# A two-layer decoder on one core: TensorE multiplies the identity by itself at four places of each pass

## The chip, the core and the metric

The kernel runs on one core of one Trainium2 chip. The metric is the device time of one execution in microseconds (us), smaller being better. The core's engines are TensorE (PE: matmuls and transpositions, each with a weight load of its own, PEld), VectorE (DVE), ScalarE (ACT), GpSimd (POOL) and SyncE (SP, which here issues the DMAs). The engines run their own instruction streams and wait for each other through semaphores. The trace also tells the clock that TensorE was granted: 1.00 is its upper level (2.4 GHz), 0.50 its lower one (1.2 GHz).

## What is computed

A batch of 32 sequences of 128 tokens with 128 features goes through two decoder layers. The first has causal attention with a distance bias, cross attention to 77 context keys and a mixture of 8 experts, 2 of which count for a token. The second has linear attention, a sampled cross attention and a spiking feed-forward. Each sublayer is added to its input and normalised:

```python
x = _layernorm(x + _L0_attn_ref(x, L0_attn_W_attn, L0_attn_b_attn, L0_attn_W_proj, L0_attn_b_proj, L0_attn_temperature), axis=-1)
x = _layernorm(x + _L0_xattn_ref(x, ctx_1024, ctx_1024, L0_xattn_Wq, L0_xattn_Wk, L0_xattn_Wv, L0_xattn_Wo, L0_xattn_bo), axis=-1)
x = _layernorm(x + _L0_ffn_ref(x, L0_ffn_gate_w, L0_ffn_fc_w, L0_ffn_proj_w), axis=-1)
x = _layernorm(x + _L1_attn_ref(x, L1_attn_w_qkv, L1_attn_w_proj, L1_attn_b_proj), axis=-1)
x = _layernorm(x + _L1_xattn_ref(ctx_1024, ctx_1024, x, mask_BxS2_if0, ...), axis=-1)
x = _layernorm(x + _L1_ffn_ref(x, L1_ffn_W_fc, L1_ffn_W_proj), axis=-1)
```

Nothing of the arithmetic of the output depends on the products that the change adds.

## The kernel before

The 32 sequences are worked in 8 groups of 4 (B = 4, 512 tokens). The work on a group has two halves. Half x is the first layer (`first` in each engine's block), half y the second (`second`). A software pipeline lays half y of one group beside half x of the next: a pass without a y half at the start, seven passes of a hardware loop with both halves, and a pass with a y half alone at the end. Within a pass the order is written out by hand: the list ORDER, made by `schedule()`, is walked by every engine, and each engine issues in this order what falls to it. So TensorE's own order is fixed, and what it waits for holds up all that is behind it.

The x half of a pass has these steps. "xT0" transposes the 4 input tiles (`transpose_x`, L451 to L455), after a wait for their DMA; "prep1" projects keys, queries and values from the transposed tiles and transposes the context. Then come 22 steps ("a1", i) of self attention over 16 chunks (4 sequences by 4 groups of 4 heads), software pipelined in `attention` (L475): at step i the scores S of chunk i (`ps<-KM,qT`), at i-4 the transposition PT of the probabilities (`ps<-early,Pq`, L493), and at i-5 the product PV with the values (`ps<-pt,VM`), four matmuls a chunk, and the output projection of a sequence at i = 11, 15, 19 and 21 (`ps<-early,oT`). Scores end at i = 15, so that steps 16 to 21 only drain. "kv2" projects the context, "xT1" transposes the normalised output (`ps<-early,xs`) after a wait for the first layer norm `ln_ready`, "prep2" makes the queries, and ("a2", i) is the cross attention, in the same pattern. "xT2" transposes the second normalised output after its wait, "gates" computes the gating logits, and ("m", 0 to 17) are the experts.

The y half lies between them. What matters here: after ("a1", 14) to ("a1", 18) stand four long strings of VectorE instructions ("place", with "scale5" before), after ("a1", 20) the transposition uT, after "kv2" the steps ("head", 0) and ("head", 1), after ("a2", 21) ("head", 15), after "xT2" ("head", 16). A head step is 5 rows of a spread matmul (`ps<-uT,pick`, 512 columns) and 12 small gathers (`ps<-tab,hit`, 32 columns).

`mm` (L448) is the helper that issues all matmuls but the transpositions. Products of PSUM live in 8 banks, whose turns are counted by `bank_free` and `product_read`. `ident` is the 128x128 identity in the tile `early`, in fp32. In the trace one fp32 matmul is two MATMUL records, one fp32 transposition is one.

Of the kernel before, what the change touches and what calls it, by code (L numbers as in the profile page):

```python
# [14 lines left out]
P = 128  # L15
# [17 lines left out]
EPS = 1e-5  # L33
VN = 3
VECTOR_ROW = range(2, H - 1)
START = (0, 0)
CHAIN = (55, 77)

# [136 lines left out]
def decoder(nc, a, out):  # L175
    NB = a["x"].shape[0]
    G = NB // B
    with ExitStack() as ctx:  # L178
# [17 lines left out]
        def bank_free(g, name):  # L196

            return turn(g, name, 1)
# [5 lines left out]
        def product_read(g, name):  # L204

            return turn(g, name, 2)

        def wr(name):

            return banks.written[banks.bank(name)]  # L210

        def em(name):

            return banks.emptied[banks.bank(name)]

        def ap(name):

            return ps[:, banks.bank(name), :]

        def run(eng, first, second):  # L220
# [7 lines left out]

            both(START, None)
            if G > 1:  # L230
# [15 lines left out]
        ident, w1_qkv, w1_o = e_["ident"], e_["w1_qkv"], e_["w1_o"]  # L246
# [38 lines left out]
        xT = sb("xT", [D, T])  # L285
# [115 lines left out]
        def _(sp):  # L401
# [25 lines left out]
            def first(g, step):  # L427
                if step == "load":
# [3 lines left out]
                    sp.dma_start(ctxin[:, :, :], src_c).then_inc(c_loaded.sem, 16)  # L432
                elif step == "prep1" and g is START:
                    sp.dma_start(bias1[:, :, :], a["c_bias1"]).then_inc(bias_loaded, 16)
# [10 lines left out]

        @block.tensor
        def _(pe):
            def mm(o, lhsT, rhs, start=True, stop=True):  # L448
                return pe.matmul(o, lhsT, rhs, start=start, stop=stop)  # L449

            def transpose_x(g, s, src):  # L451
                pe.wait_ge(em(("xT", s)), bank_free(g, ("xT", s)))
# [20 lines left out]
            def attention(g, s, i):  # L473
                nk = (P, NKEY)[s - 1]
                rows = (P, NKP)[s - 1]  # L475
                b = output_of(i)
                if b is not None:
                    pe.wait_ge(o_ready.sem, o_ready.at(g, (s - 1) * B + b + 1))
                    pe.wait_ge(em(("y", s, b)), bank_free(g, ("y", s, b)))
                    mm(ap(("y", s, b))[:, 0:D], oT[:, b % 2, :], (w1_o, w2_o)[s - 1][:, :])\  # L480
                        .then_inc(wr(("y", s, b)), 1)
                if i < NCHUNK:
                    b = i // NCH
                    pe.wait_ge(km_ready.sem, km_ready.at(g, (s - 1) * NCHUNK + i + 1))
                    pe.wait_ge(em(("S", s, i)), bank_free(g, ("S", s, i)))
                    mm(ap(("S", s, i))[:, 0:HC * nk], qT[:, b * P:(b + 1) * P], KM[:, i % 4, :, 0:nk])\
                        .then_inc(wr(("S", s, i)), 1)
                if 4 <= i < NCHUNK + 4:
                    k = i - 4
                    pe.wait_ge(probs.sem, probs.at(g, (s - 1) * NCHUNK + k + 1))  # L490
                    pe.wait_ge(em(("PT", s, k)), bank_free(g, ("PT", s, k)))
                    for n in range(HC):
                        m = pe.transpose(ap(("PT", s, k))[0:nk, n * P:(n + 1) * P], Pq[:, k % 4, n, 0:nk],  # L493
                                         ident[:, :])
                    m.then_inc(wr(("PT", s, k)), 1)
                if 5 <= i < NCHUNK + 5:
                    b, c = divmod(i - 5, NCH)
                    name = ("PV", s, b)
                    if c == 0:
                        pe.wait_ge(vm_ready.sem, vm_ready.at(g, (s - 1) * B + b + 1))  # L500
                        pe.wait_ge(em(name), bank_free(g, name))
                    pe.wait_ge(em(("PT", s, i - 5)), product_read(g, ("PT", s, i - 5)))
                    for n in range(HC):
                        half, r = divmod(c * HC + n, HH)
                        m = mm(ap(name)[:, half * P:(half + 1) * P], VM[0:rows, b % 2, half, r * P:(r + 1) * P],
                               PT[s - 1][0:rows, (i - 5) % 2, n * P:(n + 1) * P], start=(r == 0), stop=(r == HH - 1))
                    if c == NCH - 1:
                        m.then_inc(wr(name), 1)

            def first(g, step):  # L510
                if step == ("a1", 0) and g is START:
                    pe.wait_ge(zeroed, NZ)
                if step == "kv2" and g is START:
                    pe.wait_ge(w2_loaded, 16 * NLOAD[1])
                if step == "xT0":
                    pe.wait_ge(x_loaded.sem, x_loaded.at(g, 16))
                    transpose_x(g, 0, xin)
                elif step == "prep1":
                    pe.wait_ge(em(("xT", 0)), product_read(g, ("xT", 0)))
                    project(g, "k1T", w1_qkv[:, D:2 * D], xT[:, :])  # L520
                    project(g, "q1T", w1_qkv[:, 0:D], xT[:, :])
                    project_rows(g, "v1", w1_qkv[:, 2 * D:3 * D], cols(xT), D)
                    pe.wait_ge(c_loaded.sem, c_loaded.at(g, 16))
                    pe.wait_ge(em("cT"), bank_free(g, "cT"))
                    for b in range(B):
                        m = pe.transpose(ap("cT")[:, b * P:b * P + NKEY], ctxin[:, b, :], ident[0:NKEY, 0:NKEY])
                    m.then_inc(wr("cT"), 1)
                elif step == "kv2":
                    project(g, "k2T", w2_k[:, :], cT[:, :, 1:1 + NKEY])
                    project_rows(g, "v2", w2_v[:, :], lambda b: cT[:, b, 1:1 + NKP], D, NKP)  # L530
                elif step == "xT1":
                    pe.wait_ge(ln_ready.sem, ln_ready.at(g, 1))
                    transpose_x(g, 1, xs)
                elif step == "prep2":
                    pe.wait_ge(em(("xT", 1)), product_read(g, ("xT", 1)))
                    project(g, "q2T", w2_q[:, :], xT[:, :])
                    pe.wait_ge(em("q2T"), product_read(g, "q2T"))
                elif step == "xT2":
                    pe.wait_ge(ln_ready.sem, ln_ready.at(g, 2))
                    transpose_x(g, 2, xs)  # L540
                elif step == "gates":
                    pe.wait_ge(em(("xT", 2)), product_read(g, ("xT", 2)))
                    project_rows(g, "gate", w3_gate[:, :], cols(xT), P)
                elif step[0] in ("a1", "a2"):
                    if step == ("a1", 0):
                        pe.wait_ge(em("q1T"), product_read(g, "q1T"))
                    attention(g, 1 if step[0] == "a1" else 2, step[1])
                elif step[0] == "tab":

                    b = step[1]  # L550
                    pe.wait_ge(em(("tab", b)), bank_free(g, ("tab", b)))
                    for s in range(2):
                        m = mm(ap(("tab", b))[0:NKP, s * 2 * D:(s + 1) * 2 * D], cT[:, b, s:s + NKP], w5_kv[:, :])
                    m.then_inc(wr(("tab", b)), 1)
                elif step[0] == "m" and step[1] % 2 == 0 and step[1] < 2 * NE:
                    e = step[1] // 2
                    for c in range(NF):
                        name = ("h", e * NF + c)
                        pe.wait_ge(em(name), bank_free(g, name))
                        mm(ap(name), w3_fc[:, e, c * P:(c + 1) * P], xT[:, :]).then_inc(wr(name), 1)  # L560
                elif step[0] == "m" and step[1] % 2 == 1 and step[1] >= 3:
                    e = step[1] // 2 - 1
                    pe.wait_ge(em(("expert", e)), bank_free(g, ("expert", e)))
                    hidden = ("h", e * NF + NF - 1)
                    pe.wait_ge(em(hidden), product_read(g, hidden))
                    for b in range(B):
                        for c in range(NF):
                            m = mm(ap(("expert", e))[:, b * P:(b + 1) * P], hT[:, e % 2, c, b * P:(b + 1) * P],
                                   w3_proj[:, e, c, :], start=(c == 0), stop=(c == NF - 1))
                    m.then_inc(wr(("expert", e)), 1)  # L570
# [117 lines left out]
        def _(act):  # L688
# [66 lines left out]
            def second(g, step):  # L755
# [19 lines left out]
                elif step[0] == "head":  # L775
                    h = step[1]
                    for n in range(NS):
                        j = h * NS + n
                        if h < H and not (n == VN and h in VECTOR_ROW):
                            act.wait_ge(wr(("hit", j)), product_done(g, ("hit", j)))  # L780
# [133 lines left out]
        def _(dve):  # L914
# [324 lines left out]
            def second(g, step):  # L1239
# [37 lines left out]
                elif step[0] == "head":  # L1277
                    h = step[1]
                    if 1 <= h <= H:
                        weight(g, h - 1, 0)  # L1280
                    if h in VECTOR_ROW:
                        j = h * NS + VN
# [102 lines left out]
```

## Time and profile before

| | |
|---|---|
| Median of 3 runs | 2091.0 us (2089.27 to 2091.06) |
| The profiled execution | 2096.47 us, of which its span is 2094.7 us |
| Mean granted clock of TensorE | 0.909 |
| TensorE busy | 1795.9 us, 86% of the span |
| VectorE busy | 1376.4 us, 66% |
| ScalarE busy | 1009.0 us, 48% |
| GpSimd busy | 632.7 us, 30% |

The span of the profiled execution lies 3.7 us over the median of the runs, its own time 5.5 us over it. A timeline row gives the start and the duration of merged instructions in us from the span's start, and, in brackets, how long the engine had been idle before and what released it. Busy time of TensorE includes time at the lower clock.

### The profile page before, as it was taken

What the parts mean: (1) busy time and instruction counts of PE and PEld (TensorE: products, weight loads), DVE (VectorE), ACT (ScalarE), POOL (GpSimd) and SP (SyncE); (2) the same over time, 40 slices, a digit from 0 to 9 for tenths busy, and PEclk for the clock granted to TensorE, in tenths of its full rate; (3) what the DMA queues carried; (4) which work ended last, traced back from release to release, by engine and by line L of the source; (5) the groups of instructions that cost most, each with busy time, mean ns of one, the idle gap of its engine ahead of it and who ended that gap; (6) DMA issues with size and microseconds to landing.
All of it is one profiled execution on the core that took longest, in us unless ns stands there. A gap on an engine that the chain in (4) does not pass through costs nothing. (4 is left out here: it accounts for less than half of the span.)

```text
span 2094.7 us, 45283 instructions
## 1 busy us (share of the span) xinstructions
PE 1795.9 (86%) x16160; PEld 1328.7 (63%) x16160; DVE 1376.4 (66%) x3215; ACT 1009.0 (48%) x1911; POOL 632.7 (30%) x915
## 2 busy tenths in 40 slices
PE   7889799987989879898899978998798987988593
PEld 4656667665767567666676666766576765766362
DVE  4545857676676667668675686766676676765565
ACT  4433466334663456524664346633476345652261
POOL 7303442054310633116320344205431072310021
PEclk9999989998999989999999989999899998999555
DMA  6000000000000000000000000000000000000000
GB/s 201 1 1 1 1 2 2 1 16 1 2 2 4 12 1 2 2 15 1 2 2 1 16 1 2 2 1 16 1 2 2 7 10 1 2 2 6 0 2 5
DMA packets 14689, 18.38 MB, mean 9 GB/s; under 512 B 1000, under 2 KB 11656, under 8 KB 14056
## 3 DMA queue, kind: packets, MB, share of 16 engines
q1 hardware_dynamic: 14440, 15.14, 2.4%
q8 instruction: 147, 2.41, 0.5%
q14 instruction: 102, 0.84, 0.1%
HBM read 13.04 MB, written 2.10 MB: 7 GB/s over the span
## 5 line engine op out<-in xcount | busy, mean ns | idle before, releaser
L781 ACT ACTIVATE hit<-ps,keys 96x512 bf16<-96x512 f32 x536 | 344.9, 680 | 119.4 <-PE ps L449 108.7
L449 PEld LDWEIGHTS ps<-tab,hit 96*128 96x128 bf16 x7680 | 298.5, 101 | 94.8 <-issue 37.1
L449 PE MATMUL ps<-uT,pick 96*96 96x512 f16 x640 | 290.8, 457 | 34.4 <-ACT hit L781 24.9
L449 PE MATMUL ps<-tab,hit 96*128 96x32 bf16 x7680 | 296.7, 180 | 0.0
L449 PE MATMUL ps<-pt,VM 96*128 96x128 f32 (+1 forms) x2048 | 288.4, 288 | 9.4 <-ACT pv L718 7.3
L906 POOL TENSOR_TENSOR scratch<-scratch 128x160 f32<-128x160 f32 x256 | 142.9, 559 | 504.0 <-DVE scratch L1190 504.0
L449 PEld LDWEIGHTS ps<-pt,VM 96*128 96x128 f32 (+1 forms) x2048 | 264.9, 203 | 16.5 <-ACT pv L718 12.6
L449 PE MATMUL ps<-xT,w_fc 128*128 128x512 f32 x512 | 243.2, 613 | 24.0 <-ACT hT L753 24.0
L753 ACT ACTIVATE hT<-ps 128x512 f32<-128x512 f32 x256 | 151.2, 597 | 233.3 <-PE ps L449 233.1
L449 PE MATMUL ps<-KM,qT 128*128 128x308 f32 (+1 forms) x512 | 233.5, 547 | 33.0 <-DVE Pq L989 11.2
L843 POOL TENSOR_TENSOR vare<-mv,power 128x4 f32<-128x4 f32 x48 | 9.7, 201 | 787.1 <-DVE mv L960 787.1
L449 PEld LDWEIGHTS ps<-w_proj,hT 128*128 128x128 f32 x2048 | 235.9, 192 | 16.3 <-issue 16.2
L1190 DVE TENSOR_TENSOR scratch<-ps,w 128x320 f32<-128x320 f32 x256 | 124.2, 487 | 181.9 <-PE ps L449 181.5
L449 PE MATMUL ps<-w_proj,hT 128*128 128x128 f32 x2048 | 237.8, 275 | 0.0
L853 POOL TENSOR_TENSOR KM<-kT,early 128x512 f32<-128x512 f32 (+1 forms) x256 | 222.6, 879 | 31.5 <-ACT kT L729 20.9
L702 ACT ACTIVATE Pq<-Pq 128x512 f32<-128x512 f32 (+1 forms) x256 | 139.4, 545 | 178.9 <-POOL Pq L880 156.9
L493 PEld LDWEIGHTS ps<-early,Pq 128*77 128x77 f32 (+1 forms) x1024 | 125.2, 147 | 137.3 <-ACT pt L691 50.3
L493 PE MATMUL ps<-early,Pq 128*77 128x128 f32 (+1 forms) x1024 | 164.2, 285 | 52.7 <-ACT pt L691 39.7
L691 ACT COPY pt<-ps 128x512 f32<-128x512 f32 (+1 forms) x256 | 148.3, 579 | 112.4 <-PE ps L493 109.8
L449 PEld LDWEIGHTS ps<-xT,w_fc 128*128 128x128 f32 x512 | 87.5, 195 | 140.9 <-ACT hT L753 99.6
L880 POOL TENSOR_TENSOR Pq<-Pq,mx 128x512 f32<-128x512 f32 x128 | 138.9, 1086 | 118.2 <-DVE mx L985 118.0
L449 PEld LDWEIGHTS ps<-KM,qT 128*128 128x128 f32 x512 | 82.3, 196 | 70.9 <-issue 26.0
(162 smaller groups left out, 2393.9 us busy)
## 6 DMA issues: line engine op xcount, KB each, us to landing
xin<-in_x_dram SPq DMA_DIRECT2D x8, 256.0 KB, 4.2
w_fc<-in_L_ffn_fc_w_dram SPq DMA_DIRECT2D x1, 2048.0 KB, 23.1
out_dram<-xs SPq DMA_DIRECT2D x16, 128.0 KB, 2.3
late<-in_late_dram SPq DMA_DIRECT2D x1, 1453.0 KB, 11.8
ctxin<-in_ctx_dram SPq DMA_DIRECT2D x8, 154.0 KB
hT<-in_mask_BxS_if_dram SPq DMA_DIRECT2D x1, 1232.0 KB, 13.9
bias<-in_c_bias_dram SPq DMA_DIRECT2D x1, 1024.0 KB, 8.7
pick<-in_c_pick_dram SPq DMA_DIRECT2D x1, 720.0 KB, 18.4
```

What stands on the lines that cost most here:

```text
L449: return pe.matmul(o, lhsT, rhs, start=start, stop=stop)
L493: m = pe.transpose(ap(("PT", s, k))[0:nk, n * P:(n + 1) * P], Pq[:, k % 4, n, 0:nk], ident[:, :])
L691: act.copy(dst, ap(name) if src is None else src).then_inc(em(name), 1)
L702: act.activation(Pq[:, k % 4, :, 0:nk], Pq[:, k % 4, :, 0:nk], ACT.Exp).then_inc(probs.sem, 1)
L753: act.activation(hT[:, e % 2, c, :], ap(name), ACT.Gelu).then_inc(em(name), 1)
L781: act.activation(hit[:, j % NHIT, :], ap(("hit", j))[0:NKP, :], ACT.Relu, bias=hitbias[:, :]).then_inc(em(("hit", j)), 1)
L843: pool.tensor_tensor(vare[:, :], mv[:, :, 1], power[:, 1, :], ALU.add).then_inc(done.sem, 1)
L853: pool.tensor_tensor(KM[:, i % 4, :, 0:nk], spread_rows(kT[:, b * nk:(b + 1) * nk], HC), headmask[:, c * HC:(c + 1) * HC].unsqueeze(2).bro ...
L880: pool.tensor_tensor(Pq[:, k % 4, :, :], Pq[:, k % 4, :, :], mx[:, k % 4, :].unsqueeze(2).broadcast_to([P, HC, P]), ALU.subtract)\
L906: pool.tensor_tensor(kvs[:, h % HH, 2 * p:2 * p + 2, :, :].rearrange("q b n e -> q (b n) e"), gwt[:, k % 4, :, :, 0, :].rearrange("q b n e ...
L1190: dve.tensor_tensor(gwt[:, k % 4, :, :, :, :].rearrange("q t n s e -> q t (n s) e"), src, bc(w, 2 * E), ALU.mult).then_inc(em(name), 1)
```

## The change

Three constants and a helper are added. `keep_busy(o, n, start)` issues n fp32 matmuls of the identity by the identity, 128 columns each, into o. None waits for anything beyond what stands ahead of it, and none signals. They are put at four places of the x half:

- ahead of the wait for the input tiles at xT0 (8 of them), for the layer norm at xT1 (4) and at xT2 (6), into the first 128 columns of the bank that the transposition then overwrites; the wait for that bank being free is put ahead of them;
- in self attention, after the four PV matmuls of steps i = 13, 14, 15, 17, 18 and 19 (3 each; steps below 12, the steps at which a sequence ends, and all of cross attention get none, since BUSY is 0), into columns 256 to 383 of the PV bank, which nobody reads; they are issued without clearing.

A pass with an x half gets 36 of these matmuls, the eight passes 288, which is 576 records beside 16160.

```diff
+BUSY = (0, 0)
+BUSY_LATE = 3
+BUSY_NORM = {0: 8, 1: 4, 2: 6}
...
-            def mm(o, lhsT, rhs, start=True, stop=True):
-                return pe.matmul(o, lhsT, rhs, start=start, stop=stop)
+            def mm(o, lhsT, rhs, start=True, stop=True, shared=False):
+                return pe.matmul(o, lhsT, rhs, start=start, stop=stop, skip_group_check=shared)
+
+            def keep_busy(o, n, start):
+
+                for _ in range(n):
+                    mm(o, ident[:, :], ident[:, :], start=start, shared=not start)
...
                     if c == NCH - 1:
                         m.then_inc(wr(name), 1)
+                    else:
+                        keep_busy(ap(name)[:, 2 * P:3 * P], BUSY[s - 1] if s == 2 or i < 12 else BUSY_LATE, False)
...
                 if step == "xT0":
+                    pe.wait_ge(em(("xT", 0)), bank_free(g, ("xT", 0)))
+                    keep_busy(ap(("xT", 0))[:, 0:P], BUSY_NORM[0], True)
                     pe.wait_ge(x_loaded.sem, x_loaded.at(g, 16))
                     transpose_x(g, 0, xin)
...
                 elif step == "xT1":
+                    pe.wait_ge(em(("xT", 1)), bank_free(g, ("xT", 1)))
+                    keep_busy(ap(("xT", 1))[:, 0:P], BUSY_NORM[1], True)
                     pe.wait_ge(ln_ready.sem, ln_ready.at(g, 1))
                     transpose_x(g, 1, xs)
...
                 elif step == "xT2":
+                    pe.wait_ge(em(("xT", 2)), bank_free(g, ("xT", 2)))
+                    keep_busy(ap(("xT", 2))[:, 0:P], BUSY_NORM[2], True)
                     pe.wait_ge(ln_ready.sem, ln_ready.at(g, 2))
                     transpose_x(g, 2, xs)
```

No instruction of another engine moves, and none of TensorE's changes its place among the others. On TensorE, in the loop's xT2, the program before has the last row of head 15 and then the transpositions (`xs` is the normalised output):

```order
L449 MATMUL ps<-uT,pick 96x512
L449 MATMUL ps<-tab,hit 128x32 x12
L539 REGISTER_ALU
L452 REGISTER_ALU
L454 MATMUL ps<-early,xs 128x128 x4
```

and the changed program has:

```order
L452 MATMUL ps<-uT,pick 96x512
L452 MATMUL ps<-tab,hit 128x32 x12
L553 REGISTER_ALU
L452 MATMUL ps<-early 128x128 x6
L555 REGISTER_ALU
L462 MATMUL ps<-early,xs 128x128 x4
```

The six matmuls of the identity stand between head 15 and the transpositions, in TensorE's one queue.

## Rows read from the trace of the kernel before

**Rows 1.** Windows: busy time (and count) by engine, then the clock, of two passes

```profile
core 0: us, PE busy (x) PEld busy (x) DVE busy (x) ACT busy (x) POOL busy (x), PEclk, DMA share, GB/s
...
437.20:687.40 250.20, 220.75 (x2020) 164.21 (x2021) 172.51 (x409) 125.90 (x239) 78.24 (x112) 0.94 0.02 4
...
935.00:1182.20 247.20, 217.56 (x2021) 162.70 (x2021) 172.64 (x410) 125.65 (x239) 78.24 (x112) 0.96 0.02 4
```

**Rows 2.** Windows, same columns: short stretches at xT0, xT2 and late self attention

```profile
683.90:687.30 3.40, 0.89 (x8) 0.69 (x7) 2.22 (x13) 0.00 (x0) 0.00 (x0) 1.00 0.10 29
687.40:690.80 3.40, 2.65 (x6) 1.54 (x7) 1.16 (x5) 0.58 (x1) 1.21 (x2) 0.50 0.03 7
...
602.00:605.40 3.40, 2.81 (x40) 1.76 (x41) 2.38 (x12) 1.88 (x3) 1.80 (x4) 0.50 0.02 5
...
745.40:748.80 3.40, 2.50 (x11) 1.81 (x9) 3.17 (x7) 0.51 (x2) 0.40 (x1) 0.50 0.00 0
```

**Rows 3.** Timeline across the loop's jump at 687 us: last expert, input DMA, xT0, first scores

```profile
679.82 4.96 PE L449 MATMUL ps<-w_proj,hT 128*128 128x128 f32 x43
...
680.67 1.04 SPq L431 DMA_DIRECT2D xin<-in_x_dram  x1
...
687.40 1.11 PE L454 MATMUL ps<-early,xin 128*128 128x128 f32 x4 [2.62 <-issue]
...
695.52 1.98 PE L449 MATMUL ps<-KM,qT 128*128 128x512 f32 x4 [0.72 <-ACT cT L691]
```

**Rows 4.** Page, DMA issues: the input tiles, KB each, median us from issue to landing

```profile
xin<-in_x_dram SPq DMA_DIRECT2D x8, 256.0 KB, 4.2
```

**Rows 5.** Timeline of TensorE at xT0 of the first loop pass, up to the first scores

```profile
185.32 0.60 PE L454 MATMUL ps<-early,xin 128*128 128x128 f32 x4
...
190.57 2.02 PE L449 MATMUL ps<-KM,qT 128*128 128x512 f32 x4 [0.73 <-ACT cT L691]
```

**Rows 6.** Timeline at xT1 of a pass at the lower clock: layer norm, transpositions, queries

```profile
513.70 1.11 DVE L967 TENSOR_SCALAR xs<-xb,mv,rs 128x128 f32<-128x128 f32 x4 [1.41 <-POOL rs L845]
...
518.48 1.09 PE L454 MATMUL ps<-early,xs 128*128 128x128 f32 x4
...
520.33 2.07 PE L449 MATMUL ps<-xT,late 128*128 128x512 f32 x2 [0.75 <-ACT xT L691]
```

**Rows 7.** Timeline of TensorE at xT1 of the next pass, at the upper clock

```profile
770.04 0.64 PE L454 MATMUL ps<-early,xs 128*128 128x128 f32 x4
771.43 1.12 PE L449 MATMUL ps<-xT,late 128*128 128x512 f32 x2 [0.75 <-ACT xT L691]
```

**Rows 8.** Timeline at xT2: layer norm, last gathers of head 15, transpositions, gate product

```profile
605.87 1.12 DVE L967 TENSOR_SCALAR xs<-xb,mv,rs 128x128 f32<-128x128 f32 x4 [1.41 <-POOL rs L845]
...
606.24 0.53 PE L449 MATMUL ps<-tab,hit 96*128 96x32 bf16 x12
...
607.11 1.11 PE L454 MATMUL ps<-early,xs 128*128 128x128 f32 x4 [0.34 <-DVE xs L967]
...
609.66 2.06 PE L449 MATMUL ps<-w_gate,xT 128*128 128x128 f32 x8
```

**Rows 9.** Timeline of late self attention, steps 16 to 21, in one pass

```profile
742.07 1.06 PE L449 MATMUL ps<-pt,VM 128*128 128x128 f32 x8
745.00 0.82 PE L493 MATMUL ps<-early,Pq 128*128 128x128 f32 x4 [1.88 <-ACT pt L691]
...
746.91 0.69 DVE L982 TENSOR_TENSOR Pq<-ps,bias 128x512 f32<-128x512 f32 x1
...
750.76 1.11 PE L493 MATMUL ps<-early,Pq 128*128 128x128 f32 x4 [2.72 <-ACT pt L691]
...
756.48 3.16 PE L449 MATMUL ps<-pt,VM 128*128 128x128 f32 x16
...
762.20 0.49 PE L449 MATMUL ps<-early,oT 128*128 128x128 f32 x2 [1.69 <-DVE oT L997]
```

**Rows 10.** Timeline of TensorE: the same steps one pass earlier, first and last row

```profile
490.50 1.06 PE L449 MATMUL ps<-pt,VM 128*128 128x128 f32 x8
...
510.15 0.49 PE L449 MATMUL ps<-early,oT 128*128 128x128 f32 x2 [1.69 <-DVE oT L997]
```

**Rows 11.** Timeline of TensorE in the first pass, without a y half: xT1 and xT2

```profile
69.09 0.76 PE L454 MATMUL ps<-early,xs 128*128 128x128 f32 x4 [3.66 <-DVE xs L967]
...
119.10 1.12 PE L454 MATMUL ps<-early,xs 128*128 128x128 f32 x4 [4.24 <-DVE xs L967]
```

## The prediction, made before the changed kernel ran

> **What bounds the kernel now.** I read the windows by pass first. A loop pass takes 247 to 250 us, of which TensorE is busy 218 to 221, at a mean granted clock of 0.94 to 0.96 [rows 1]. Since a clock of 0.50 and one of 1.00 are the only levels, a mean of 0.94 says that 12% of the pass, some 30 us, ran at the lower level. Were all of these 30 us TensorE's own dense work, the lower clock would cost half of it, 15 us a pass; that is the most that a change of this kind could win, and the reader is to ask for each slow stretch how much of it is on the path. Short windows find four slow stretches in a pass: one at xT0 (full level up to 687.3, low from there), one late in self attention, one at xT1 in some passes, one at xT2 [rows 2]. The clock fell after TensorE had been waiting (0.89 us of work in the 3.40 us before 687.3).
>
> Then the timelines at the four places, to see whether TensorE waits where the new matmuls stand. This is the point of the whole case: a matmul that fills a wait is free, one that stands where the engine arrives late is paid for in full, as all that follows on TensorE is in a fixed order.
>
> **The price of one filler.** 43 records of 128 columns in fp32 take 4.96 us at the upper level [rows 3], 0.115 us each, and a filler is two of them: 0.23 us. At the lower level 8 records take 2.06 us [rows 8]; without the tail of the last that is about 0.23 us a record, 0.46 us a filler. (The Trainium skill, "TensorE: Matmul & The Clock Gate", section "Back-to-back issue gap", gives about 81 ns for a weight load and a 128 column bf16 matmul in a long stream; the fp32 record here takes 115. By the page's figure the gross cost below would be 0.7 of mine and the sum about +11 us in place of +25.)
>
> **xT0, 8 fillers: 1.8 us at the upper level, 3.7 at the lower.** The idle 2.62 us ahead of the transpositions is put down to "issue" [rows 3]. The DMA of the tiles was issued at 680.67, and lands 4.2 us later by the median [rows 4], at about 684.9, and the transpositions start at 687.40. So this is no wait for data; it is TensorE's way through the loop's jump, and the fillers stand behind the jump, with the transpositions. They fill nothing there. What follows is serial: transpositions, ScalarE's copy, keys, queries, values, then the first scores, 8.1 us after the start of the transpositions where the clock is low [rows 3], 5.25 us where it is full [rows 5]. So warming up gives back up to 2.9 us in such a pass. Two of the six jumps look like this one (transpositions of about 1.1 us), in four the transpositions take 0.65 and the clock falls just after. Two passes: 3.7 - 2.9 = +0.8 each. Four passes: the fillers start at the full level and partly run into the fall, 2.7, and give back half of 2.9: +1.2 each. The first loop pass has a full clock and no jump: +1.8. In the first pass of all the fillers may run ahead of the tiles' landing: 0. Sum 1.6 + 4.8 + 1.8 = +8.2 us. Bounds: +0.1 a pass on average if the fillers keep the clock up, +3.7 if they change nothing of it.
>
> **xT1, 4 fillers: 0.9 us or 1.85.** VectorE has the norm ready at 513.70 + 1.11 = 514.81, and TensorE comes to the transpositions at 518.48, with no idle time before them [rows 6]: it was at heads 0 and 1. So there is no wait to fill. In the first pass there is (3.66 us idle [rows 11]), and there the fillers are free. In four of the seven loop passes xT1 runs at the full level [rows 7]: 4 x 0.9 = 3.7. In three it is slow: 1.85, and if the fillers bring the clock back sooner they save up to 0.45 in the transpositions (1.09 against 0.64) and 0.95 in the queries (2.07 against 1.12) [rows 6, 7]; I take about half, so +1.0 each. Sum +6.7 us. VectorE, idle through this stretch, hides nothing: first scores, row maxima and the rest of the cross attention start later by as much.
>
> **xT2, 6 fillers: 1.4 us or 2.8.** Here TensorE waits, but 0.34 us [rows 8], in all seven loop passes alike (each has transpositions of 1.11 us after 0.34 idle). The clock is already low from 602.0 on, before the place, so the fillers cannot prevent this fall; they run at 0.46 each and cost 2.8 - 0.3 = 2.5. If the clock comes back during them, the transpositions save 0.45 and the gate product 1.0 (2.06 against the 1.06 of eight such records at the upper level [rows 9], first row), perhaps a bit more in the first expert: I take 1.1 regained, +1.4 a pass, 7 x 1.4 = +9.8 us. Bounds +0.9 and +2.5.
>
> **Late self attention, 18 fillers: 4.1 us at the upper level.** Here the waits are real: 1.88 and 2.72 us before the transpositions of steps 17 and 18, and TensorE is released by ScalarE, behind GpSimd and VectorE, whose "place" string keeps the scores' step waiting until 746.91 [rows 9]. The fillers of steps 13, 14 and 15 (2.1 us) just use up the first wait; those of 17 and 18 lie in the second and in the one for the third output. The fillers of step 19 are followed at once by the PV of step 20, from which ScalarE, VectorE and the last output product follow in series, so 0.7 us (1.4 at the low clock) is on the path. Against that, from step 16's PV to the last output product it takes 20.13 us in the pass whose clock stays low longest, 19.65 in one with a shorter fall [rows 9, 10], so a clock that never fell might give about 1 us. I take 0 a pass, bounds -0.5 and +1.4.
>
> **The first pass** has no y half and denser late steps, where up to 18 x 0.23 = 4.1 us may be paid, and fillers at xT1 and xT2 that are free in waits of 3.66 and 4.24 us [rows 11] and may give back 3 to 4 us of clock. I take 0. The last pass has no fillers.
>
> **Sum:** 8.2 + 6.7 + 9.8 = +24.7 us. On the profiled execution, 2096.5 + 24.7 = 2121; the median of runs lies 5.5 us lower, so 2091.0 + 24.7 = 2115.7 us, +1.2%. Gross, the fillers that are on the path cost about 47 us and the clock gives back about 22.
>
> **The rivals.**
>
> *Faster: the fillers keep the clock up.* For it: each fall follows a stretch with little work on TensorE, and fillers add work there. Priced by the same rows, with every one of the four falls gone: xT0 1.8 paid, 2.9 regained in two passes and half of it in four, +0.1 on average; xT1 0.9 paid, 1.4 regained in three passes of seven, +0.3; xT2 1.4 paid, of which 0.3 and a further 1 us lie in a wait that grows once head 15 runs at the full level, 1.5 and the slow first expert (about 1) regained, -2.4; late -0.9. That is -2.9 a pass, -20 us over seven, 2071 us. It decides if the clock is full both when xT0's fillers begin and when xT2's do. Against it: the fall at xT2 comes 5 us before its fillers, in the cross attention, where none are added. The Trainium skill says as a rule ("TensorE: Matmul & The Clock Gate", "Part 1: The HAM clock gate") that the throttled state is the default and that activity releases it; by that rule alone the change gains, and this rival is its size here. 0.20.
>
> *No difference.* The clock is kept up at xT0 (+0.1) and in the late steps (-0.9), as in the rival above, but falls ahead of xT2 as before (+0.9, its lower bound), and xT1 costs +0.7: 7 x 0.8 = +6 us, less some 4 that the first pass regains: 2093 us. 0.10.
>
> *Much slower: the fillers run at the lower clock and bring nothing back.* 3.7 + 1.85 + 2.5 + 1.4 = 9.5 us in a slow pass, some 7 on average, 50 us: 2140. It decides where the clock would have come back at its own time anyhow. Against it: at 687 the low stretch is long enough for fillers to take its place. 0.08.
>
> *The change doesn't do what it says*, in that TensorE doesn't wait at xT0 and xT1, is not a separate case: it is my forecast.
>
> **How the numbers follow.** Forecast 2116 us, with its own range 2098 to 2130, 0.62. The range for 8 in 10 must reach into the faster rival, where half of it lies above 2072; upward it takes in most of the much slower case: 2074 to 2136. About 0.2% is what a measurement of this kernel can tell from no change. Faster 0.20, same 0.10, slower 0.70.
>
> **What would show it right or wrong.** Right: the transpositions of xT0, xT1 and xT2 start later after their predecessor by the fillers' time, with fillers of 0.23 or 0.46 us; the loop passes take 3 to 4 us longer; the mean clock rises a little (0.95 to 0.97), so that the clock improves while the time gets worse. VectorE's "place" string ends when it did. Wrong: if the mean clock in loop passes comes to 0.98 and the clock at xT2's gate product is full; if a wait shows in front of xT1's transpositions; or if the idle time at the jump shrinks by what the fillers take, which would mean that it was a wait after all.

## The result, and where it lies in the trace

Over 11 runs each the changed kernel takes 2116.67 us (median) against 2091.06 us: the ratio is 1.0103, with a 95% interval of 1.0076 to 1.0131. It is slower by 16 to 27 us by this interval. Its runs spread over 20 us, from 2103.07 at a mean granted clock of 0.937 to 2123.67 at 0.926. The profiled execution is one of the shorter, 2107.85 us with a span of 2106.0, so what its rows explain is the +11.3 us of this span over the one before.

The page of the changed kernel: span, TensorE's busy time, its clock in 40 slices.

```profile
span 2106.0 us, 46457 instructions
...
PE 1831.4 (87%) x16736; PEld 1380.4 (66%) x16736; DVE 1375.1 (65%) x3215; ACT 1009.4 (48%) x1911; POOL 632.4 (30%) x915
...
PEclk9999999999999999999999999999899999999655
```

The clock got better, 0.935 against 0.909 in the mean, and the time got worse. Windows of three of its loop passes (busy time and count by engine, then the clock):

```profile
687.80:935.60 247.80, 222.06 (x2092) 168.80 (x2092) 171.66 (x401) 125.73 (x239) 78.21 (x112) 0.98 0.02 5
1184.80:1434.00 249.20, 223.68 (x2092) 170.60 (x2092) 171.65 (x401) 125.74 (x239) 78.19 (x112) 0.97 0.02 5
1435.50:1689.20 253.70, 227.34 (x2093) 171.08 (x2093) 171.81 (x403) 126.20 (x239) 78.18 (x112) 0.95 0.02 4
```

Beside [rows 1]: 72 records more a pass. The first two passes have a clock of 0.97 to 0.98 in place of 0.94 to 0.96 and are no shorter. The third is one of three passes (of the six that have another behind them) which take 250.5 to 253.7 us at 0.95 to 0.96.

To see where a pass gains and loses, I took the start of the same rows in every pass of both traces (end of the last expert, fillers, transpositions at xT0, first scores, last output product, xT1, first scores of cross attention, its last output product, xT2, gate product), and summed passes 1 to 6 of the loop, in us. (At the end of self attention the row taken is the one right behind the last output product, some 0.3 us after its start. The expectations below call this point y3.)

| Stretch | before | changed | difference |
|---|---|---|---|
| idle at the loop's jump | 11.2 | 9.0 | -2.2 |
| fillers at xT0 | 0 | 14.3 | +14.3 |
| xT0's transpositions to first scores | 43.1 | 31.7 | -11.4 |
| first scores to last output product (late fillers) | 403.2 | 399.1 | -4.0 |
| last output product to xT1's transpositions (fillers) | 46.5 | 54.8 | +8.3 |
| xT1 to first scores of cross attention | 23.1 | 21.5 | -1.6 |
| those scores to its last output product | 464.4 | 461.8 | -2.6 |
| from there to xT2's transpositions (fillers) | 34.7 | 46.8 | +12.2 |
| xT2 to gate product | 15.3 | 12.1 | -3.2 |
| gate product to the last expert's end | 450.7 | 450.2 | -0.5 |
| sum | 1492.2 | 1501.4 | +9.2 |

The first pass is 0.9 us longer, what follows pass 6 is 1.2 us longer. Now the rows behind it. TensorE's timeline of the changed kernel across the jump, beside [rows 3]:

```profile
683.84 3.96 PE L452 MATMUL ps<-w_proj,hT 128*128 128x128 f32 x34
689.73 2.05 PE L452 MATMUL ps<-early 128*128 128x128 f32 x16 [1.93 <-issue]
691.61 0.60 PE L462 MATMUL ps<-early,xin 128*128 128x128 f32 x4
...
696.83 1.98 PE L452 MATMUL ps<-KM,qT 128*128 128x512 f32 x4 [0.72 <-ACT cT L707]
```

The 8 fillers come behind the idle 1.93 us, not in it. They take 1.88 us, and from the transpositions to the first scores it is now 5.22 us, as in [rows 5], where it was 8.12 in [rows 3]. In four of the six passes behind a jump the fillers take 1.9 us, in two, at the lower clock, 3.4 to 3.5. At xT1, in a slow and in a fast pass of before, [rows 6, 7], the timeline of the changed kernel has:

```profile
520.13 1.68 PE L452 MATMUL ps<-early 128*128 128x128 f32 x8
521.65 0.60 PE L462 MATMUL ps<-early,xs 128*128 128x128 f32 x4
523.00 1.12 PE L452 MATMUL ps<-xT,late 128*128 128x512 f32 x2 [0.75 <-ACT xT L707]
...
770.78 1.14 PE L452 MATMUL ps<-early 128*128 128x128 f32 x8
771.75 0.60 PE L462 MATMUL ps<-early,xs 128*128 128x128 f32 x4
```

No wait before the fillers and none behind them: they are in front of the transpositions in full, 1.52 and 0.97 us. In exchange the slow one of before (transpositions 1.09, queries 2.07) is now fast (0.60, 1.12). The reverse happens too: pass 6 was fast at xT1 before, and is slow now, with 1.84 us of fillers, 1.06 of transpositions and 2.07 of queries. At xT2, beside [rows 8]:

```profile
606.47 1.12 DVE L983 TENSOR_SCALAR xs<-xb,mv,rs 128x128 f32<-128x128 f32 x4 [1.41 <-POOL rs L861]
...
607.21 2.91 PE L452 MATMUL ps<-early 128*128 128x128 f32 x12
...
609.91 0.66 PE L462 MATMUL ps<-early,xs 128*128 128x128 f32 x4
...
611.91 1.14 PE L452 MATMUL ps<-w_gate,xT 128*128 128x128 f32 x8
```

VectorE is ready at 607.59; the transpositions start at 609.91, 2.3 us late, where the wait was 0.34 us before. The fillers cost 0.45 us each, and the clock comes back with them: transpositions 0.66 in place of 1.11, gate product 1.14 in place of 2.06.

### The profile page after: what moved, and what is told of

The parts are those of the page before. It is cut to its first block and busy times, and to the rows that moved or that the text cites. A ratio compares the mean times of both kernels' runs of the same rounds, so it can differ in the third digit from the quotient of the medians.

```text
span 2106.0 us, 46457 instructions
## 1 busy us (share of the span) xinstructions
PE 1831.4 (87%) x16736; PEld 1380.4 (66%) x16736; DVE 1375.1 (65%) x3215; ACT 1009.4 (48%) x1911; POOL 632.4 (30%) x915
## 5 line engine op out<-in xcount | busy, mean ns | idle before, releaser
L452 PE MATMUL ps<-pt,VM 96*128 96x128 f32 (+1 forms) x2048 | 280.0, 282 | 11.6 <-ACT pv L734 9.6
L452 PEld LDWEIGHTS ps<-pt,VM 96*128 96x128 f32 (+1 forms) x2048 | 255.5, 196 | 18.5 <-ACT pv L734 14.5
L452 PE MATMUL ps<-KM,qT 128*128 128x308 f32 (+1 forms) x512 | 229.6, 538 | 35.0 <-DVE Pq L1005 11.3
L998 DVE TENSOR_TENSOR Pq<-ps,bias 128x512 f32<-128x512 f32 x128 | 87.3, 682 | 62.1 <-PE ps L452 51.0
## 6 DMA issues: line engine op xcount, KB each, us to landing
hT<-in_mask_BxS_if_dram SPq DMA_DIRECT2D x1, 1232.0 KB, 13.5
```

What stands on the lines that cost most here:

```text
L452: return pe.matmul(o, lhsT, rhs, start=start, stop=stop, skip_group_check=shared)
L998: dve.tensor_tensor(Pq[:, k % 4, :, :], src, bias1[:, c * HC:(c + 1) * HC, :], ALU.add)\
```

## The experiments

Each experiment keeps some of the fillers, and was timed against the kernel before on the same chip. In all tables a ratio under 1 is faster than before, and where I turn a ratio into us, it is of 2095 us. Kernels timed on different chips are compared by their ratios. What I read pass by pass is from one profiled execution of each kernel.

### Each place alone

```diff
-BUSY_LATE = 3
-BUSY_NORM = {0: 8, 1: 4, 2: 6}
+BUSY_LATE = 0
+BUSY_NORM = {0: 8, 1: 0, 2: 0}
```

and the same with {0: 0, 1: 4, 2: 0}, with {0: 0, 1: 0, 2: 6}, and with BUSY_LATE = 3 and no others.

> Only the 8 matmuls at xT0 are kept. The sum of the prediction gives this place +8.2 us. The trace of the changed kernel reads otherwise: over passes 1 to 6 the fillers take 14.3 us there, the way from the transpositions to the first scores gets 11.4 us shorter and the idle time at the jump 2.2 us shorter, +0.7 us net, to which the start of the kernel adds about +1. Rival (what the fillers cost elsewhere comes from here, by a shift of where the clock falls later in the pass): more than +10 us, with longer cross attention and unchanged xT0. I expect +1 to +4 us.

> Only the 4 matmuls at xT1 are kept. The prediction gives +6.7 us; the trace of the changed kernel has y3 to xT1 8.3 us longer and xT1 to the first scores of cross attention 1.6 us shorter in passes 1 to 6, +6.7 in six passes. As TensorE comes late to this place, each filler should cost its full 0.23 us at the upper level: at least 4 x 0.23 x 7 = 6.5 us less what slow passes regain. Rival (late fillers, not those of xT1, make y3 to xT1 longer): 0 to +2 us. I expect +5 to +7 us.

> Only the 6 matmuls at xT2 are kept. The prediction gives +9.8 us; the trace of the changed kernel has xT2 start 12.2 us later in passes 1 to 6 and 3.7 us regained up to the end of the pass: +8.5 in six, +10 in seven. Rival (the clock comes back during the fillers and pays for them): 0 to +3 us. I expect +8 to +10 us, with fillers at about 0.46 us each at the beginning and transpositions of 0.66 us.

> Only the 18 matmuls of late self attention are kept. The prediction gives 0 us (bounds -0.5 and +1.4 a pass, up to +4 in the first pass). The trace of the changed kernel has first scores to last output product 4.0 us shorter in passes 1 to 6, where the clock no longer falls for 13.7 us, and 3.3 us longer in the first pass. Rival (fillers on the path wherever they stand): 18 x 0.23 x 8 = +33 us. I expect -3 to +2 us.

| Fillers at | median us | ratio, 95% interval | in us | prediction's term |
|---|---|---|---|---|
| xT0 | 2095.15 | 1.0006 (0.9982 to 1.0030) | +1 | +8.2 |
| xT1 | 2090.45 | 0.9982 (0.9967 to 0.9997) | -4 | +6.7 |
| xT2 | 2095.65 | 0.9998 (0.9979 to 1.0017) | 0 | +9.8 |
| late self attention | 2080.09 | 0.9933 (0.9910 to 0.9957) | -14 | 0 |

Every place alone is 7 to 14 us better than its term. Only xT0 came out as expected from the first trace. The three others missed: xT1 by 9 us and with the other sign, xT2 by 8, late self attention by 11. The timeline of the kernel with xT1's fillers has:

```profile
511.52 1.14 PE L452 MATMUL ps<-early 128*128 128x128 f32 x8
512.50 0.60 PE L462 MATMUL ps<-early,xs 128*128 128x128 f32 x4
513.85 1.12 PE L452 MATMUL ps<-xT,late 128*128 128x512 f32 x2 [0.75 <-ACT xT L707]
```

The four fillers take 0.98 us, and six of the seven loop passes look like this. From the last output product to cross attention's last output product such a pass takes 88.4 us. Before, it was 87.5 to 87.8 in the four passes at the full clock and 90.9 to 92.9 in the three others. So four fillers lose 0.9 us in a fast pass, as forecast.

The win is not at their place. In these six passes the clock was full already ahead of the fillers: from the last output product to the first of them it is 7.5 us, as in the fast passes of before, where the slow ones have 8.0 to 8.4. The one pass that came slow to the fillers takes 90.1 us. In all kernels here with these four fillers, 13 passes came slow to xT1 and take 91.4 us in the mean (89.9 to 93.4); in the kernels without any filler there, apart from the one with fillers ahead of the jump, 14 did and take 91.3 (90.9 to 93.0). So in a slow pass the fillers pay for themselves in the mean and no more. What differs is how many passes are slow: one here, three before, and each costs 3.4 to 5.5 us. By this the stretch is 4.4 us shorter over the seven passes, its fillers included. Nothing shows that xT1's fillers do this reliably, as with other fillers beside them four passes of seven are slow. This trace is also of the shortest of the kernel's runs, 2086.44 us.

xT2 alone loses what was forecast at its place (transpositions 2.2 us later in each pass, 0.6 us regained up to the gate product, and from there between 0.9 regained and 0.8 lost), but gets it back at xT0, where in four of passes 1 to 6 the clock was full without any filler (5.25 us from transpositions to first scores, once in six before). So where the clock falls in a pass changed with matmuls that stand in another part of the pass.

### Late fillers together with one other place, and the three others together

```diff
-BUSY_NORM = {0: 8, 1: 4, 2: 6}
+BUSY_NORM = {0: 8, 1: 0, 2: 0}
```

and the same with {0: 0, 1: 4, 2: 0} and {0: 0, 1: 0, 2: 6}; the fourth is the changed kernel with BUSY_LATE = 0.

> Late self attention's fillers (alone: 0.67% faster, -14 us) and xT0's (alone: no difference). If the places add up: -14 us. If the fillers at xT0 pay only in passes whose clock would be low there, as its traces show (fillers +1.9 us, way to the first scores 5.2 in place of 6.9, idle at the jump -0.3 a pass), it is the same: -14 to -12 us. If something about three or four places together makes the whole slower, a first part of that shows here: 0 or above.

> Late self attention's fillers and xT1's (alone: 0.18% faster, -4 us). If the places add up: -18 us. Rival (what the four fillers won alone was a clock that the late fillers keep up by themselves: with them alone xT1 was at the full level in five of six loop passes, so the four fillers now cost their 0.95 us a pass and win nothing): -14 + 6.5 = -7 to -8 us, with y3 to xT1 at 8.5 us against 7.5, and the way from xT1 on unchanged.

> Late self attention's fillers and xT2's (alone: no difference, though its passes lose 2.2 us before xT2 and regain 0.6 to 1.5 behind it; the rest came from xT0, at the full clock in four of six passes). If the places add up: -14 us. Rival (the net loss at xT2 is there in each pass, 0.7 to 2.4 us, and the gain at xT0 was where its passes happened to lie): -14 + 5 to 11 = -9 to -3 us.

> The whole change without late self attention's fillers. If the places add up (0, -4 and 0 us alone): -4 us. If the late fillers do the same in company as alone: 14 us above the whole change's +24, so +38 us. Rival (the three places share one gain, and each pays its fillers when together: xT0 +0.5, xT1 +0.95, xT2 +1.5 a pass against a pass at the full clock): -2 to +12 us; then late fillers in company would cost 12 us or more.

| Fillers at | median us | ratio, 95% interval | in us | sum of the single ones |
|---|---|---|---|---|
| late and xT0 | 2098.53 | 1.0015 (0.9994 to 1.0036) | +3 | -13 |
| late and xT1 | 2094.15 | 0.9982 (0.9969 to 0.9995) | -4 | -18 |
| late and xT2 | 2106.30 | 1.0049 (1.0028 to 1.0070) | +10 | -14 |
| xT0, xT1 and xT2 | 2100.46 | 1.0020 (1.0004 to 1.0036) | +4 | -3 |
| all (the change) | 2116.67 | 1.0103 (1.0076 to 1.0131) | +22 | -17 |

The places don't add up. On top of the late fillers each other place costs a lot: xT0 17 us, xT1 10, xT2 24. For xT1 and xT2 I had expected this sign (that they pay only where the clock would be low), though less of it; for xT0 I had expected nothing. The three others without the late fillers cost 4 us, within the rival's range, so in their company the late fillers cost 18 us, where alone they win 14. The windows of two passes of the kernel with late fillers alone, and of the one with late fillers and xT0:

```profile
435.50:680.90 245.40, 220.69 (x2056) 166.28 (x2056) 171.69 (x401) 125.78 (x239) 78.25 (x112) 0.97 0.02 5
680.90:926.60 245.70, 220.87 (x2057) 166.22 (x2056) 171.66 (x401) 125.76 (x239) 78.25 (x112) 0.97 0.02 5
```

```profile
688.70:937.90 249.20, 224.86 (x2073) 169.83 (x2072) 171.71 (x401) 125.83 (x239) 78.32 (x112) 0.95 0.02 5
937.90:1186.90 249.00, 223.94 (x2072) 168.98 (x2072) 171.72 (x401) 125.85 (x239) 78.30 (x112) 0.96 0.02 5
```

With late fillers alone passes 2 to 6 take 245.4 to 246.2 us, one like the other. With xT0's fillers added, passes 3, 4 and 5 take 248.9 to 249.5. TensorE's timeline says what happens at xT0 there:

```profile
690.57 2.50 PE L452 MATMUL ps<-early 128*128 128x128 f32 x16 [1.86 <-issue]
692.86 1.06 PE L462 MATMUL ps<-early,xin 128*128 128x128 f32 x4
694.67 3.77 PE L452 MATMUL ps<-xT,early 128*128 128x512 f32 x4 [0.75 <-ACT xT L707]
...
700.57 1.98 PE L452 MATMUL ps<-KM,qT 128*128 128x512 f32 x4 [0.73 <-ACT cT L707]
```

The clock falls while the fillers run, and everything behind them up to the first scores is slow: 2.3 to 2.6 us of fillers and 7.4 to 7.7 us to the first scores, in four of the seven loop passes, against no fillers and 6.7 to 6.95 us with late ones alone. The same fillers that shortened this way to 5.2 us in the kernel where they stood alone lengthen it here by 0.5 to 0.8 us, which with their own time makes 3.1 us in such a pass. With late fillers and xT1's it is much the same at xT1, whose fillers run slow in four of the seven loop passes; the timeline in one of them, and the windows of that pass and the next:

```profile
516.80 2.05 PE L452 MATMUL ps<-early 128*128 128x128 f32 x8
518.65 1.06 PE L462 MATMUL ps<-early,xs 128*128 128x128 f32 x4
520.46 2.07 PE L452 MATMUL ps<-xT,late 128*128 128x512 f32 x2 [0.75 <-ACT xT L707]
```

```profile
432.60:685.10 252.50, 226.20 (x2065) 169.09 (x2064) 171.63 (x401) 126.23 (x239) 78.26 (x112) 0.94 0.02 4
685.10:931.60 246.50, 221.32 (x2064) 167.04 (x2064) 171.66 (x401) 125.77 (x239) 78.24 (x112) 0.97 0.02 4
```

A pass that meets these slow stretches takes 252.5 us, the next, which misses them, 246.5, in the same program. The 6 us between them are more than the price of any place's fillers.

### What a filler costs where TensorE comes late

```diff
-BUSY_LATE = 3
-BUSY_NORM = {0: 8, 1: 4, 2: 6}
+BUSY_LATE = 0
+BUSY_NORM = {0: 0, 1: 16, 2: 0}
```

> As e2_xt1, with 16 fillers at xT1 in place of 4. Theory (each filler on a path where TensorE comes late costs its 0.23 us in full): 12 x 0.23 x 7 = +19 us against e2_xt1, with y3 to xT1 at 8.5 + 2.8 = 11.3 us; some 3 us more where they are slow; first pass +2 (its wait holds 3.7 us). Rival (they lie in a wait of the other engines and are hidden, as e2's time suggests): within 4 us of e2_xt1.

Measured: 2114.29 us, ratio 1.0080 (1.0057 to 1.0104), by the ratios 21 us over the kernel with 4 there. The theory had 19, and a few more where the clock is low. Its timeline of TensorE in two passes:

```profile
768.19 3.82 PE L452 MATMUL ps<-early 128*128 128x128 f32 x32
771.84 0.60 PE L462 MATMUL ps<-early,xs 128*128 128x128 f32 x4
...
1018.61 4.66 PE L452 MATMUL ps<-early 128*128 128x128 f32 x32
1023.11 0.60 PE L462 MATMUL ps<-early,xs 128*128 128x128 f32 x4
```

From the first filler to the transpositions it is 3.65 us at the full clock, 0.228 us a filler, and 4.4 to 4.7 us in five of the seven passes, whose first fillers run slow. So the path and its price stand as the prediction had them: 12 more fillers take 3.2 us more a pass, and no wait behind them gets shorter in a loop pass, as there is none. What fillers cost at their place is one thing, how many passes then meet a low clock is another, and the second had no term.

### Fillers ahead of the loop's jump

Late fillers only in loop passes, with the condition that the next section shows, none at xT0 to xT2, and eight behind the last expert:

```diff
+                elif step == "end":
+                    pe.wait_ge(em(("tab", B - 1)), product_read(g, ("tab", B - 1)))
+                    keep_busy(ap(("tab", B - 1))[:, 0:P], 8, True)
```

> As e9_late_loop, and 8 fillers behind the last expert's matmuls, ahead of the loop's jump, instead of at xT0 behind it. Theory (the idle 1.6 to 2.6 us is the jump's fetching, and matmuls queued ahead of it run meanwhile): the fillers take 1.9 us of which most lies in the jump's idle time, so the time from the last expert to the transpositions stays within 1 us of e9's 2 us, and the clock at xT0 is full: xT0 to first scores 5.2 in place of 6.9: 0 to -1.5 us a pass, -10 to 0 us against e9. Rival (the sequencer takes the jump only when the queued matmuls are through): the jump's idle time stays behind the fillers, +1.9 a pass, up to +13 us against e9.

Measured: 2096.56 us, ratio 0.9984 (0.9958 to 1.0011), by the ratios 18 us over the kernel without these eight, which is more than even the rival gave (up to 13). Its runs lie between 2074.29 and 2118.51 us; the profile is of the longest, so I read from it only the order of things at the jump:

```profile
938.84 0.94 PE L452 MATMUL ps<-w_proj,hT 128*128 128x128 f32 x7
939.62 1.95 PE L452 MATMUL ps<-early 128*128 128x128 f32 x16
943.41 0.63 PE L462 MATMUL ps<-early,xin 128*128 128x128 f32 x4 [1.84 <-issue]
```

The rival holds in its order: the idle 1.84 us stands behind the fillers, and so it is at all six jumps (1.65 to 2.12 us). The jump's idle time begins when the matmuls ahead of it are through. Eight matmuls filled it neither from behind, in the changed kernel, nor from ahead, here. Where the other 5 us and more come from is not shown.

### Late fillers in the loop only, and only from step 17 on

```diff
-                        keep_busy(ap(name)[:, 2 * P:3 * P], BUSY[s - 1] if s == 2 or i < 12 else BUSY_LATE, False)
+                        keep_busy(ap(name)[:, 2 * P:3 * P], BUSY[s - 1] if s == 2 or i < 12 or g is START else BUSY_LATE, False)
```

with BUSY_NORM all 0; the second has `i < 16` in place of `i < 12`.

> Late self attention's fillers alone, but none in the first pass (no y half, no wait there: with them it took 3.3 us longer up to its last output product). If the 14 us that late fillers win come from the loop passes: 3 us better still, -17 us (0.8% faster). Rival (the win hangs on where the passes lie in time and not on these waits; a shift of 3 us at the start may undo it): between -14 and 0 us, with loop passes of 248 to 250 us in place of 245.6.

> As e9_late_loop (1.0% faster than before, -21 us), with fillers behind steps 17, 18 and 19 only, and none behind 13, 14 and 15. In the kernel before the clock falls ahead of step 17's transpositions, in or behind the wait that follows step 16. Theory (the fillers of 13 to 15 move TensorE's work into that wait, and so hold the clock up; those of 17 to 19 only add to it): most of the win is lost, -8 to 0 us against before, and first scores to last output product takes 66.5 to 67.5 us again. Rival (the fillers of 17 to 19 fill the longer waits of 2.7 to 3.6 us and do the work): -21 to -15 us, with that way at 65.9 us.

| Late fillers | median us | ratio, 95% interval |
|---|---|---|
| in all eight passes, six steps | 2080.09 | 0.9933 (0.9910 to 0.9957) |
| in the seven loop passes, six steps | 2074.99 | 0.9899 (0.9875 to 0.9922) |
| in the seven loop passes, steps 17 to 19 | 2074.92 | 0.9891 (0.9871 to 0.9911) |

In the first pass TensorE hardly waits at these steps, and the fillers took it 3.3 us longer to the last output product; without them it is 5 us less by the medians and 7 by the ratios, where 3 were expected. And half of the fillers do it all: my theory that steps 13 to 15 matter, by which at most 8 us were to be left, falls, and the rival holds, at -23 us (it had -21 to -15). The timeline of TensorE before, one pass ahead of [rows 9], and that of the last kernel:

```profile
499.20 0.78 PE L493 MATMUL ps<-early,Pq 128*128 128x128 f32 x4 [3.64 <-ACT pt L691]
```

```profile
980.64 0.83 PE L452 MATMUL ps<-early 128*128 128x128 f32 x6
984.44 0.69 PE L501 MATMUL ps<-early,Pq 128*128 128x128 f32 x4 [2.97 <-ACT pt L707]
...
986.64 1.49 PE L452 MATMUL ps<-early 128*128 128x128 f32 x6
...
994.73 0.49 PE L452 MATMUL ps<-early,oT 128*128 128x128 f32 x2 [1.69 <-DVE oT L1013]
```

The first three fillers stand in the longest wait of these steps, which is still 2.97 us behind them and was 3.64 without them in the passes of before whose clock fell behind this wait. They do not keep the clock up: it falls behind this wait, as in those passes. But it comes back sooner. Windows of these steps show it, of the kernel before and then of this one (the clock is the third number from the end):

```profile
745.50:759.00 13.50, 9.44 (x40) 8.24 (x39) 11.28 (x24) 3.06 (x7) 1.04 (x1) 0.50 0.01 1
```

```profile
980.00:984.50 4.50, 1.53 (x15) 1.34 (x14) 4.27 (x7) 1.22 (x2) 1.04 (x1) 1.00 0.00 0
984.50:988.00 3.50, 3.50 (x18) 3.33 (x18) 3.08 (x9) 0.58 (x1) 0.00 (x0) 0.56 0.00 0
988.00:996.00 8.00, 5.95 (x45) 5.24 (x45) 5.42 (x15) 3.18 (x9) 0.00 (x0) 0.98 0.01 3
```

The low stretch here lasts under 4 us in all seven loop passes; in those of before it lasts 7 to 14. From first scores to last output product a loop pass takes 65.8 to 65.9 us (66.8 in the first) where it took 66.5 to 68.5 before, and passes 2 to 6 take 245.5 to 245.9 us each. Most of the win lies elsewhere. Of the 24 us between the two traces, over the seven loop passes, 7.6 lie in this stretch, 12.4 between it and the end of cross attention, where no pass is slow at xT1 any more (three were), and 3.8 at xT0, from the transpositions to the first scores. No filler stands at either of these two places. This version beats both kernels: 2074.92 us, 1.1% under the kernel before, and about 2% under the changed one (0.9891 against 1.0103).

## Why the prediction came out, step by step

The time (2116 forecast, 2116.67 measured), its direction and its main statement, a better clock and a longer time, came true. The sum under it did not: its terms were taken one by one as if independent, and singly they measure +1, -4, 0 and -14 us, -17 together, where the prediction had +24.7. That the whole lands on +22 (by the ratio) to +25.6 (by the medians) is in good part luck, as two errors cancelled: each place alone is better than its term, and together they cost what no term had. Little of either is in what the fillers cost where they stand. The sum had no term for the low stretches that come and go at places without fillers.

- **What bounds the kernel, and that TensorE doesn't wait at xT0 and xT1:** right. The fillers stand behind the jump's idle time and ahead of the transpositions with no wait on either side, at 0.23 and up to 0.46 us each, and twelve more at xT1 cost 21 us.
- **xT0:** its gross price was a bit high (14.3 us measured in passes 1 to 6, 17 by the prediction's terms), its regained time near (11.4, against 10). The condition was missed: whether the fall comes before, in or behind the fillers decides between 5.2 and 7.7 us to the first scores. Alone +1 us in place of +8.2.
- **xT1:** 0.9 us in a fast pass is right; in a slow one the fillers cost nothing net, not +1.0, which would make the term about +4. What failed is that three of seven passes were taken to be slow with the fillers as without. A slow pass costs 3.4 to 5.5 us up to the end of the cross attention (90.9 to 92.9 us against 87.5), and in the trace with these fillers alone there is one. Alone -4 us in place of +6.7.
- **xT2:** the step itself is right: +12.2 and -3.7 us in six passes is +8.5, where 7 x 1.4 scaled to six is 8.4. What the term missed is what happens elsewhere: alone the place measures 0, and in its trace the seven ways from xT0's transpositions to the first scores are 8.7 us shorter together.
- **Late self attention, "I take 0 a pass":** the failing step with the largest size. It is -14 us, and -21 without the first pass, where the bound of -0.5 a pass allowed -3.5. That most of the fillers there fit into real waits was right: from first scores to the row behind the last output product it is 65.8 to 66.2 us with them in most loop passes, and 65.5 without them in the two passes of the kernel with xT0's fillers alone whose low stretch there was as short. But the prediction read this clock's worth from the difference of two slow passes, 20.13 and 19.65 us, and never against a pass with a short low stretch, and it left out what follows at xT1 and xT0. (Its faster rival had -0.9 a pass here, beyond the bound of -0.5 that its own sum gave.)
- **The first pass at 0:** +0.9 us in the trace, 3.3 paid in the late steps, the rest regained.
- **The rivals:** the faster one was wrong for the whole change and right for one of its places. Here the Trainium skill's rule ("TensorE: Matmul & The Clock Gate", "Part 1: The HAM clock gate"), by which activity releases a throttled clock, is borne out by the trace, with a mean of 0.935 against 0.909; the time went the other way, as the activity was paid for on the path. Added activity did not always help, though: with late fillers and xT0's the clock fell while xT0's fillers ran.
- **The signs that were to show it right or wrong:** the fillers' time and the later transpositions came as written, and no wait shows in front of xT1's transpositions in a loop pass. The loop passes were to take 3 to 4 us longer; in the trace they take 1.5 us longer, and this trace is of one of the shorter runs. One sign of being wrong came half true: the gate product behind xT2 runs at the full clock in all seven loop passes, but the mean clock of a loop pass is 0.95 to 0.98 and comes to 0.98 in one only.

**What stays open.** Why late fillers' 14 us vanish as soon as any second place is added is only half explained. Shown is that passes of one program range from 246 to 252.5 us, that the difference is made of slow stretches at xT0, xT1 and late self attention, and that these lie in other passes in each kernel with other matmuls. Not shown is what would keep the passes at the short length, nor what decides in which passes the slow stretches lie: no run here shifted a pass without adding work to TensorE. And each reading by passes rests on one execution, while the runs of one kernel lie 3 to 24 us apart, in one kernel 44; no trace here shows how the passes differ between two runs of the same kernel.

## What to carry to other kernels

Before filling TensorE's idle time to keep its clock, look at each place for a wait that another engine's data ends and that is longer than the filling: nine fillers a pass in a stretch with such waits won 1.1%, and 18 there (in the first pass too) won 0.7%, which 18 more where the engine came late, or all but late, turned into a loss of 1.0%. An idle time put down to "issue" at a loop's jump is not such a wait. Where low stretches of the clock come and go with what is added anywhere in the pass, effects of single edits don't add up, so time each alone and the whole, and take out what does not pay in company. And look for the effect of an edit at places that it does not touch: the larger part of the best kernel's win lies there.

## What the runs showed of the hardware

The loop's jump costs TensorE 1.4 to 3.5 us of idle time in each pass, and matmuls queued ahead of it don't hide it (1.84 us behind 1.95 us of them). The spread of a kernel's runs on one core went with its clock: 2103.07 us at 0.937, 2123.67 at 0.926. And the same instructions can make a pass of 246.5 or 252.5 us next to each other. Few matmuls in a wait left the clock to fall behind it all the same, but shortened the low stretch: in the best kernel the clock is back within 4 us (0.56, then 0.98), where it was at 0.50 for 13.5 us in a pass of the kernel before.
